# Key masks of two heads per 64 rows in the second cross attention, with two kinds of score matmul side by side

### Which function is being tuned?

```python
def _L1_xattn_ref(x, y, Wq, bq, Wk, bk, Wv, bv, W1, b1, W2, b2):
    ...
    q = (x @ Wq + bq).reshape(B, N, NUM_HEADS, HEAD_DIM)
    k = (y @ Wk + bk).reshape(B, M, NUM_HEADS, HEAD_DIM)
    v = (y @ Wv + bv).reshape(B, M, NUM_HEADS, HEAD_DIM)
    scale = 1.0 / np.sqrt(HEAD_DIM)
    scores = jnp.einsum('bnhd,bmhd->bhnm', q, k) * scale
    attn = jax.nn.softmax(scores, axis=-1)
    out = jnp.einsum('bhnm,bmhd->bnhd', attn, v).reshape(B, N, IMAGE_DIM)
    h = jax.nn.relu(out @ W1 + b1)
    return h @ W2 + b2
...
x = x + _L1_xattn_ref(_layernorm(x, axis=-1), ctx_768, ...)
```

### Which lines change?

- Groups 1 to 3 have two key tiles instead of four: a tile keeps one of the two heads in rows 0 to 63 and one of the two in rows 64 to 127 (heads 0 and 2, or 1 and 3, of the group). Group 0 keeps its four tiles. The mask of a pair is the sum of two masks.
- Matmuls read a head's half of the rows alone: the turned ones in all groups, the natural ones in groups 1 to 3.
- The natural scores of a group are taken in the order 2, 0, 3, 1. One of their two matmuls stands between the two matmuls of each turned step, in the other half of the rows.
- Where no natural scores are left, two turned steps are interleaved, and the order of the heads is 0, 2, 1, 3.
- Six natural scores stand ahead of the first turned step instead of seven. One filler matmul of the clock is left out.

```diff
@@ keys @@
-        def keys(k, a=0, b=M, rows=slice(0, P)):
-
-            k0 = k % (2 * JY) * M
-            return (KS01, KS23)[k // (2 * JY)][rows, k0 + a:k0 + b]
+        def key_tiles(g):
+
+            return JY + 2 * g
+
+        def keys(tile, a=0, b=M, rows=slice(0, P)):
+
+            k0 = tile % (2 * JY) * M
+            return (KS01, KS3)[tile // (2 * JY)][rows, k0 + a:k0 + b]
+
+        def key_tile(k):
+
+            g, j = k // JY, k % JY
+            return j if g == 0 else key_tiles(g - 1) + j % 2
+
+        def half_rows(k):
+
+            return slice(k % JY // 2 * 2 * BY, (k % JY // 2 + 1) * 2 * BY)
+
+        def head_scored(s):
+
+            return s // JY * JY + (2, 0, 3, 1)[s % JY]
+
+        def heads_turned(g):
+
+            return ((0, 1, 2, 3) if g < GY - 1 else (0, 2, 1, 3)) + ((0, 1, 2, 3) if g < GY - 2 else (0, 2, 1, 3))
@@ TensorE @@
-            def e_scores(k):
-                g, j = k // JY, k % JY
-
-                pe.wait_ge(S["e_ks"], k + 1)
+            def e_scores_free(s):
+                g, j = s // JY, s % JY
+
+                pe.wait_ge(S["e_ks"], key_tiles(g))
...
-                if k >= 2:
-                    pe.wait_ge(S["e_max"], maxima_done(k - 2))
-                for i in range(NT):
-                    last = mm(PP[k % 2][:, i * M:(i + 1) * M], QS[:, g * N + i * P:g * N + (i + 1) * P],
-                              keys(k))
-                last.then_inc(S["e_s"], 1)
+                if s >= 2:
+                    pe.wait_ge(S["e_max"], maxima_done(s - 2))
+
+            def e_scores_tile(s, i):
+                g, k = s // JY, head_scored(s)
+                rows = slice(0, P) if g == 0 else half_rows(k)
+                last = mm(PP[s % 2][:, i * M:(i + 1) * M], QS[rows, g * N + i * P:g * N + (i + 1) * P],
+                          keys(key_tile(k), rows=rows))
+                if i == NT - 1:
+                    last.then_inc(S["e_s"], 1)
+
+            def e_scores(s):
+                e_scores_free(s)
+                for i in range(NT):
+                    e_scores_tile(s, i)
...
+            def e_turned_tile(g, n, q):
+                k, head = n // JY, JY * g + heads_turned(g)[n]
+                mt, rows = 2 * k + q, half_rows(head)
+                last = mm(pb(turned_bank(2 * JY * g + n), q * N, (q + 1) * N),
+                          keys(key_tile(head), mt * P, (mt + 1) * P, rows), QA[g % 2][rows, :])
+                if q == 1:
+                    last.then_inc(S["e_st"], 1)
+
+            def e_turned_beside_scores(g, n, s):
+                e_turned_free(g, n)
+                if n % 2 == 0:
+                    e_scores_free(s)
+                e_turned_tile(g, n, 0)
+                e_scores_tile(s, n % 2)
+                e_turned_tile(g, n, 1)
+
+            def e_turned_pair(g, n):
+                e_turned_free(g, n)
+                e_turned_free(g, n + 1)
                 for q in range(2):
-                    mt = 2 * k + q
-                    last = mm(pb(turned_bank(u), q * N, (q + 1) * N), keys(JY * g + j, mt * P, (mt + 1) * P), QA[g % 2][:, :])
-                last.then_inc(S["e_st"], 1)
+                    e_turned_tile(g, n, q)
+                    e_turned_tile(g, n + 1, q)
...
-            ahead = JY + 3
-            for k in range(JY + 1):
-                e_scores(k)
-                keep_clock(4, 3)
+            ahead = JY + 2
+            for s in range(JY + 1):
+                e_scores(s)
+                keep_clock(4, 3 if s < JY else 2)
             e_maxima(0)
-            for k in range(JY + 1, ahead):
-                e_scores(k)
+            for s in range(JY + 1, ahead):
+                e_scores(s)
             for g in range(GY):
                 for n in range(2 * JY):
-                    e_turned(g, n)
-                    k = ahead + JY * g + n // 2
-                    if n % 2 == 1 and k < HY:
-                        e_scores(k)
+                    s = ahead + JY * g + n // 2
+                    if s < HY:
+                        e_turned_beside_scores(g, n, s)
+                    elif n % 2 == 0:
+                        e_turned_pair(g, n)
@@ ScalarE @@
-                    if L == "c" and q < 2 * (GY - 1):
-                        for k in (2 * q, 2 * q + 1):
-                            e_head_keys(k)
+                    if L == "c" and q < GY:
+                        for tile in (2 * q, 2 * q + 1):
+                            e_head_keys(tile)
...
-            def e_head_keys(k):
-                g, j = k // JY, k % JY
+            def e_head_keys(tile):
+                g = max(tile // 2 - 1, 0)
+                mask = col("ew", "heads", tile, tile + 1) if g == 0 else pairs_mask[:, tile % 2:tile % 2 + 1]
                 act.wait_ge(S["e_kprep"], g + 2)
-                A(keys(k), KW[:, g * M:(g + 1) * M], ACT.Copy, scale=col("ew", "heads", j, j + 1)).then_inc(S["e_ks"], 1)
+                A(keys(tile), KW[:, g * M:(g + 1) * M], ACT.Copy,
+                  scale=mask).then_inc(S["e_ks"], 1)
...
-            for k in range(JY * (GY - 1), HY):
-                e_head_keys(k)
+            for tile in range(key_tiles(GY - 2), key_tiles(GY - 1)):
+                e_head_keys(tile)
@@ VectorE @@
+                    V.tensor_tensor(pairs_mask[:, :], col("ew", "heads", 0, 2), col("ew", "heads", 2, 4), ALU.add)
...
-            def e_maximum(k):
-                g, j = k // JY, k % JY
-                dve.wait_ge(S["e_s"], k + 1)
+            def e_maximum(s):
+                g, j = s // JY, head_scored(s) % JY
+                dve.wait_ge(S["e_s"], s + 1)
```

### What does the profiler show before the change?

The page is one execution under the profiler, slowest core; times in us unless marked ns, Lnnn a source line. Parts: engine busy times, 40 slices in busy tenths (PEclk is TensorE's granted clock), DMA queues, the critical chain, the costliest instruction groups (busy, mean ns, idle before and its releaser), DMA issues.

```text
span 178.5 us, 3363 instructions; the slowest of 8 cores (176.2 to 178.5 us)
## 1 busy us (share of the span) xinstructions
PE 165.4 (93%) x1194; PEld 122.9 (69%) x1199; DVE 108.1 (61%) x306; ACT 102.7 (57%) x249; POOL 77.3 (43%) x145
## 2 busy tenths in 40 slices
PE   6779999999998989989999989999999999999992
PEld 2355967677664558949999556547676646599991
DVE  2526667766514656568965744699887311676675
ACT  3248696666832563656985453937767762473330
POOL 3303667666923449936910303499920000133340
PEclk9999999999999999999999999999999999999999
DMA  4999999500000000000000330000000000000001
GB/s 95 175 391 349 322 314 350 198 29 0 0 4 0 0 0 4 0 0 0 4 0 4 123 127 4 0 0 0 0 4 0 0 4 0 0 0 6 0 0 29
DMA packets 2995, 11.31 MB, mean 63 GB/s; under 512 B 322, under 2 KB 1475, under 8 KB 2212
## 3 DMA queue, kind: packets, MB, share of 16 engines
q1 hardware_dynamic: 2980, 11.11, 19.4%
HBM read 10.98 MB, written 0.13 MB: 62 GB/s over the span
## 4 chain that ended last, share of the span: by engine, by line
PE 63%; DVE 14%; ACT 12%; DMA 4%; issue 4%; POOL 1%; SPq 1%; DVEq 0%; ACTq 0%
PE PP L235 58%; ACT a_probs L1019 5%; DVE e_max L1678 5%; DMA a_wqk<-in_wqk 4%; DVE a_qk_low L1295 2%; DVE a_negmax L1327 2%; PE PP L697 2%; ACT a_qk_high L1012 1%; ACT a_probsT L1027 1%; ACT e_probsT L1236 1%; PE PP L534 1%; PE PP L477 1%; DVE pack_start L1496 1%; ACT a_outT L1031 1%; ACT b_values_out L1054 1%
## 5 line engine op out<-in xcount | busy, mean ns | idle before, releaser
L371 POOL TENSOR_TENSOR rstd<-bn_mean_var,minus_half 128x2 f32<-128x2 f32 (+1 forms) x6 | 4.5, 755 | 43.9 <-DVE bn_mean_var L1267 42.4
L235 PE MATMUL PP<-ones_for_clock 128*128 128x512 bf16 x74 | 20.6, 408 | 1.7 <-POOL ones_for_clock L394 1.3
L1236 ACT ACTIVATE e_probsT<-PP 128x512 f32<-128x512 f32 x32 | 17.7, 600 | 6.5 <-PE PP L235 6.1
L1678 DVE TENSOR_REDUCE e_max<-PP 128x2 f32<-128x1024 f32 x16 | 18.9, 1218 | 1.4 <-PE PP L235 1.2
L1019 ACT ACTIVATE a_probs<-PP,a_negmax 128x256 f32<-128x256 f32 x32 | 14.8, 474 | 6.4 <-DVE a_negmax L1327 6.4
L409 POOL TENSOR_SCALAR a_probs<-a_probs,a_recip 128x256 f32<-128x256 f32 x32 | 14.9, 481 | 7.8 <-DVE a_recip L1339 7.6
L1496 DVE SCALAR_TENSOR_TENSOR pack_start<-PP,router,pack_start 128x128 f32<-128x128 f32 x50 | 14.3, 343 | 5.0 <-PE PP L235 4.7
L235 PEld LDWEIGHTS PP<-ones_for_clock 128*128 128x128 bf16 x79 | 7.5, 104 | 10.9 <-issue 4.7
L462 POOL TENSOR_TENSOR hidden<-silu,up 128x256 f32<-128x256 f32 x9 | 6.7, 741 | 14.3 <-ACT silu L1154 14.3
L235 PE MATMUL PP<-e_q_with_max,e_k_stacked 128*128 128x256 f32 x64 | 12.7, 305 | 0.0
L235 PEld LDWEIGHTS PP<-e_q_with_max,e_k_stacked 128*128 128x128 f32 x64 | 9.4, 188 | 4.6 <-ACT e_probsT L1236 3.6
(11 more groups left out here) (271 smaller groups left out, 435.6 us busy)
## 6 DMA issues: line engine op xcount, KB each, us to landing
c_w<-in_w SPq DMA_DIRECT2D x2, 1024.0 KB, 14.5
pack_fw<-in_fw SPq DMA_DIRECT2D x1, 1104.0 KB, 25.9
f_gate<-in_fg SPq DMA_DIRECT2D x1, 1088.0 KB, 15.5
f_up<-in_fu SPq DMA_DIRECT2D x1, 1088.0 KB, 5.3
pack_cw<-in_cw SPq DMA_DIRECT2D x1, 1028.0 KB, 18.2
pack_ew<-in_ew SPq DMA_DIRECT2D x1, 838.0 KB
a_wqk<-in_wqk SPq DMA_DIRECT2D x1, 768.0 KB
pack_aw<-in_aw SPq DMA_DIRECT2D x1, 768.0 KB, 11.3
```

The costliest lines, as they stand in the source:

```text
L235: return mm_(o, l, r, start=first, stop=last)
L1236: A(PTE[k][:, 2 * j * N:(2 * j + 2) * N], pb(turned_bank(u)), ACT.Exp, scale=1.0 / math.sqrt(EY)).then_inc(S["e_exp"], 1)
L1678: V.tensor_reduce(ME[g % 2][:, :].rearrange("p (t j) -> p t j", j=JY)[:, :, j:j + 1], PP[k % 2][:, :].rearrange("p (t m) -> p t m", m=M), ...
```

### How long did it take before?

| | us |
|---|---|
| median of 3 runs | 180.68 |
| lowest, highest | 180.44, 181.17 |
| span of the profiled execution, slowest core | 178.5 |
| spans of the 8 cores | 176.2 to 178.5 |
| TensorE matmuls busy | 165.4 (93%) |
| VectorE busy | 108.1 (61%) |
| ScalarE busy | 102.7 (57%) |
| GpSimd busy | 77.3 (43%) |

### What was expected?

TensorE was taken to bound the second cross attention, with nearly full VectorE and ScalarE behind it. The order's loss and return cancelled, leaving minus 0.2 us for the keys and minus 0.1 elsewhere: 180.4 us, range 178.6 to 182.0.

### What happened to the run time?

New time over old: 1.0424, so slower.

The changed kernel takes 188.97 us (median of 6 runs, 187.80 to 206.29) against 180.79 us before (median of 6 runs, 180.44 to 181.17): a ratio of 1.0424, with a 95% interval of 1.0373 to 1.0475. It is slower by 4.2%.

A forecast was written before the change was run, and what follows sets the result against it.

The forecast's parts named there:

- TensorE's work saved: Second cross attention: scores beside turned scores cost TensorE about 0.44 us less per head, 4.4 us over ten heads.
- VectorE's maxima late: Second cross attention: split scores and one head fewer ahead make VectorE wait; last maximum about 0.6 us later.
- the order: Second cross attention: scores straddle two turned tiles, one head fewer ahead; last maximum 0.6 us late, given back after it.
- three places: VectorE's waits where weighing or maxima split a head's scores: about 0.8 us each, instead of 0.66 and 1.4 us at two.
- given back later: After the last maximum ScalarE has ten exponentials left instead of eleven, which returns the 0.6 us.
- The gain: Second cross attention: side-by-side scores save TensorE 4.4 us over ten heads; faster matmuls bring about 3 us at most.
- The 0.2 us for fewer key tiles: ScalarE masks 10 key tiles instead of 16, mostly where it isn't the limit: 0.2 us saved.
- The other side: VectorE's waits add up with the 0.5 us from turned tile to exponential at every weighing: 182.0 us; slower by over 0.5%, chance 0.29.

### Why was the prediction wrong?

The prediction was 180.4 us, at most 182.0, and the kernel took 188.97 us. Its account had two sides, TensorE's work saved and VectorE's maxima late, and both at the full clock. The main cause was on neither.

**The main cause: the stage's matmuls on 64 rows let TensorE's clock fall to half.** This was missing from the prediction altogether; it took the full clock of before for granted, and put the cost at nothing. In the changed kernel every core spent 3.4 to 17.1 us of the second cross attention at 1.2 instead of 2.4 GHz, and by the line through its cores each such microsecond made the stage 0.30 us longer (0.37 on a second chip). On the slowest core, with 13.7 us at half clock, the stage took 42.8 us instead of 35.8; by the line 4.3 of these 7.0 us go with the clock. With the old order put back (both score matmuls of a head behind one turned step, seven heads ahead), on 64 rows with pair masks, the kernel took 2.6% longer than before (1.4 to 3.8%) with the heads scored in the order 2, 0, 3, 1; there, and with them scored in the order 0, 2, 1, 3, the clock fell on all eight cores. With the new order on 128 rows it fell on none in this stage.

The shares depend on how they are read. Cores with the same time at half can be compared without a line. At about 10.2 us at half, the stage took 39.7 to 40.3 us with the old order on 64 rows and 41.1 to 41.3 in the changed kernel; at 13.6 to 13.7 us, 41.8 and 42.7 to 42.8; at about 17 us, 42.2 to 42.4 and 43.9. Read so, about 6.0 of the slowest core's 7.0 us come with the 64 rows and their clock, and 1.0 with the order. At the full clock the order alone costs 4.0 us (below), so the two do not add up. Either alone took the kernel past the 182.0 us: 186.76 us with the old order on 64 rows, where the kernel before took 181.68, and 186.17 with the new order on 128 rows, where it took 183.49.

It was neither idleness nor side-by-side. With the old order on 64 rows and the heads scored in the order 0, 2, 1, 3, TensorE was busy for 3.74 of the 4 us ahead of the fall on one core, and on five cores no two score matmuls had started less than 0.115 us apart until then (0.112 in the kernel before); with the new order on 128 rows the clock stayed full at 3.06 and at 2.71 of 4 us. In the section "What's actually happening" of Part 1 of the page TensorE: Matmul & The Clock Gate, the Trainium skill says that the gate is set by how busy the engine has been recently. By that rule, with busy time read from the matmul rows, the first kernel should have kept the clock sooner than the second; the trace does not agree, and the measurement decides: here the rows in use mattered, not the time in use.

**The second cause: the order, named in the prediction and mis-sized.** A head's two score matmuls now stand one step apart, and one head fewer is scored ahead. The prediction said that VectorE would wait about 0.8 us at three places, that the last maximum would be about 0.6 us late, and that this would be given back later. Heads 9, 11, 12, 13 and 15 were named, but only three waits were priced. Its own sum does not come out either: three times 0.8 us against 0.66 and 1.4 us is 0.3 us more, not 0.6. The places were right, the sizes were not: with the new order on 128 rows and the clock full, five heads waited 1.59, 1.02, 1.05, 0.91 and 0.98 us, VectorE waited 6.5 us for TensorE before its maxima instead of 1.2, and the stage took 39.8 us instead of 35.8. From the first maximum to the last it was 26.5 us instead of 22.1, and of these 4.4 us only 0.4 were given back later, where the prediction had 0.6 lost and 0.6 given back. In the changed kernel, on a core whose clock was full until 134 us, the twelfth maximum was 2.4 us late by 131.4 us; the full-clock end of the line through its cores puts the loss of the stage at 2.7 us. That one late head holds up its group's maxima and these the next group's turned scores is how I read the chain of waits, which goes to and fro between VectorE and TensorE; no run takes one such wait away by itself.

**The gain: right as a mechanism, not seen in the time.** The prediction said that a score matmul beside turned ones would free about 4.4 us of TensorE. The two do start together, at 122.30 us on a core with the full clock. And from 120 to 132 us TensorE was busy there for only 2.87 to 2.91 of every 4 us, where before it had no gap from 121.8 to 134.2 us. But where both score matmuls stood beside the second turned step, with the order's loss undone, the stage at full clock was 36.0 us by extrapolation, no better than before, and at 10.2 us at half it took 39.8 and 39.9 us, against 39.7 and 40.1 with the old order. VectorE's 16 maxima take 19 us one after the other and ScalarE's exponentials about 18; that TensorE's spare time became waiting for these is my reading, and no run makes either of them shorter.

**The 0.2 us for fewer key tiles** could not be seen: the first maximum started at 111.3 to 114.3 us on the eight cores, against 111.6 to 114.0 before.

**The other side** was given as 182.0 us, by waits that add up. The direction was named, but the clock was not in it, and the order only as waits that add up; it was too low by 7 us.

### What carries over to other kernels?

Before a matmul is cut to fewer rows, ask what its unused rows did. The 96 zeroed rows of every key tile added nothing to the result, but with them the clock stayed full; four turned matmuls on half of the rows took the same 0.63 us at the full clock as on all of them, and the clock of the stage was lost. Where two engines hand work to and fro in a fixed order, spreading one handover over two steps delays everything that stands behind its second half; keep the whole handover in one place. With both halves in one step, and one head more ahead, the stage took 39.8 and 39.9 us on cores with 10.2 us at half clock, against 41.1 to 41.3 us with the halves in two steps.

### What did the runs show of the hardware?

- Matmuls on 64 rows can lose the full clock with TensorE busy for 3.74 of the 4 us ahead, while layer a's matmuls on 64 rows, at a pair each 0.12 us, kept it. What tells the two apart was not tried; in layer a they come in bursts, one of them of twelve matmuls in 1.0 us (30.52 to 31.49 on core 6 of the kernel before), in both halves side by side, with matmuls on 128 rows between. The pair masks were not tried apart from the 64 rows, but by the code a matmul on one half of the rows reads one of the pair's two heads alone.
- How long a core stays at half differs between the cores of one execution and between executions (3.4 to 17.1 us in one profile of the changed kernel, 6.8 to 17.1 in the other). The kernel's time is that of the slowest core, so it follows the cores with a long stay. What decides the length was not found.
- By an estimate from the two levels of the clock, each us at half would make the stage 0.5 us longer if TensorE alone set the pace, since half a microsecond's work is done in it. The lines through the cores give 0.30 to 0.38 us. That fits a stage in which VectorE and ScalarE set part of the pace.
- On the first chip of the experiments two cores of a die had a granted clock of 0.81 in a dense stretch of layer c, and the two others 1.00 (with the old order on 64 rows, cores 5 and 6):

```profile
90.00:94.00 4.00, 4.00 (x37) 4.00 (x36) 2.42 (x6) 0.80 (x2) 0.00 (x0) 1.00 0.00 0
...
90.00:94.00 4.00, 4.00 (x32) 4.00 (x31) 2.32 (x6) 0.60 (x1) 0.00 (x0) 0.81 0.01 2
```

  In the section "Seeing it yourself" of Part 1 of the page TensorE: Matmul & The Clock Gate, the Trainium skill describes a limiter that takes a whole die to 13/16 (0.81) once three of its cores run dense matmuls. The level agrees; that only two of the four cores showed it does not.
